# Units of different phases take turns, and GpSimd's third part comes ahead of the residual's sum

## What was changed

The order of the units comes from a list. `ordered()` takes at each place the group whose next unit has the lowest `slot`, among the groups whose unit before lies at least 8 places back (4 for an MLP unit); where none is ready it leaves the place empty. Units of self-attention, cross-attention and MLP, and of neighbouring layers, then stand between one another. An MLP unit's statistics and normalisation move from 6 and 5 steps ahead of its own to one step ahead, its transposes to the head of its own step; the moments get a second buffer. Counts of semaphores and buffers go by the new order. In GpSimd's step the third part of q and k comes before the residual's sum.

```diff
-UNITS = GROUPS * len(PHASES)
+KINDS = len(set(p["kind"] for p in PHASES))
+
+
+CYCLE = KINDS * GROUPS
+GAP = {SELF: 8, CROSS: 8, MLP: 4}
+
+
+def slot(phase, group):
+    layer, kind = divmod(phase, KINDS)
+    pair, second = divmod(group, 2)
+    return CYCLE * layer + 2 * KINDS * pair + ((0, 2), (9, 13), (16, 17))[kind][second]
+
+def ordered():
+
+    order, at, done = [], [None] * GROUPS, [0] * GROUPS
+    while min(done) < len(PHASES):
+        ready = [g for g in range(GROUPS) if done[g] < len(PHASES) and
+                 (done[g] == 0 or len(order) - at[g] >= GAP[PHASES[done[g]]["kind"]])]
+        g = min(ready, key=lambda g: slot(done[g], g), default=None)
+        if g is None:
+            order.append(None)
+            continue
+        at[g] = len(order)
+        order.append((done[g], g))
+        done[g] += 1
+    return order
+
+
+ORDER = ordered()
+UNITS = len(ORDER)
+FIRST, LAST = -6, UNITS + 1
+PLACE = {u: n for n, u in enumerate(ORDER) if u is not None}
...
-        self.number, self.p, self.i = n, PHASES[n // GROUPS], n % GROUPS
+        self.number, (self.phase, self.i) = n, ORDER[n]
+        self.p = PHASES[self.phase]
         self.kind, self.layer = self.p["kind"], self.p["layer"]
         self.T = N if self.kind == SELF else C
         self.attends = self.kind != MLP
         self.turned = self.p["rope"] is not None
-        self.par = n % 2
+        self.par = self.n() % 2
+
+        self.before = PLACE.get((self.phase - 1, self.i))
+        self.opens = all(PLACE[self.phase, g] >= n for g in range(GROUPS))
...
+        self.ahead, self.stat = [u if attending(u) else None for u in (self.ahead, self.stat)]
+        self.mlp = self.now if self.now and not attending(self.now) else None
+        self.nextmlp = self.soon if self.soon and not attending(self.soon) else None
...
+NORMS = [u.number for s in steps(FIRST, LAST) for u in (s.mlp, s.ahead) if u]
+RANK = {n: k for k, n in enumerate(NORMS)}
+NORMED = np.cumsum([sum(u is not None for u in (s.mlp, s.ahead)) for s in steps(FIRST, LAST)]).tolist()
...
-        MV = sb("MV", [N, GB, 2])
+        MV = sb("MV", [N, 2, GB, 2])
...
                 if now:
                     probabilities(s.now, 0)
+                elif s.mlp:
+                    normed(s.mlp)
...
                     negated(s.soon)
                 if s.ahead:
                     normalise(s.ahead)
+                if attending(s.split):
+                    third_part(s.split)
                 if s.old:
                     add(s.old)
-                if attending(s.split):
-                    third_part(s.split)
+                if s.nextmlp:
+                    normalise(s.nextmlp)
...
             def stats(u):
-                n = u.n()
-                wait(dve, "x_ready", n + 1)
+                n = RANK[u.number]
+                wait(dve, "x_ready", u.i + 1 if u.before is None else GROUPS + before("unit", u.before) + 1)
                 wait(dve, "ln_moments", n)
                 for b in range(GB):
                     last = dve.bn_stats(ST[:, b, :], X[:, u.seq(b), :])
                 last.then_inc(S["ln_stats"], 1)
                 wait(dve, "ln_stats", n + 1)
-                wait(dve, "xn_ready", n)
+
+                wait(dve, "xn_ready", n - 1)
                 for b in range(GB):
-                    last = dve.bn_aggr(MV[:, b, :], ST[:, b, :])
+                    last = dve.bn_aggr(MV[:, n % 2, b, :], ST[:, b, :])
                 last.then_inc(S["ln_moments"], 1)
...
                 if scored:
                     maxima(s.next, 2)
+                if s.nextmlp:
+                    stats(s.nextmlp)
                 if s.stat:
                     stats(s.stat)
...
             def m_transpose(u, s):
                 if attending(s.split) and s.split.turned:
                     wait(pe, "rope_parts", 2 * (s.split.n("rope") + 1))
-                elif not attending(s.split):
-                    wait(pe, "xnt_ready", before("unit", s.n + 5))
+                wait(pe, "xnt_ready", RANK[s.mlp.number] + 1 if s.mlp else normed_by(s.n - 1))
+                wait(pe, "mt_ready", u.n("att"))
                 wait(pe, "neg_ready", u.n("att") + 1)
                 pe.transpose(XBM, MHL[:, :, :, :].rearrange("p s a c -> p (s a c)"), IDB[:, :]).then_inc(S["m_psum"], 1)
 
             def normed(u, s):
-                if attending(s.soon):
-                    wait(pe, "mt_ready", s.soon.n("att") + 1)
-                elif attending(s.split) and s.split.turned:
+                rank = RANK[u.number]
+
+                if attending(s.split) and s.split.turned:
                     wait(pe, "rope_parts", 2 * (s.split.n("rope") + 1))
-                else:
-                    wait(pe, "xnt_ready", u.n())
-                wait(pe, "xn_ready", u.n() + 1)
+                wait(pe, "mt_ready", before("att", s.n + (1 if u is s.mlp else 2)))
+                wait(pe, "xnt_ready", rank)
+                wait(pe, "xn_ready", rank + 1)
...
                 now, late, old, soon = [attending(u) for u in (s.now, s.late, s.old, s.soon)]
                 scored = attending(s.next)
+                if s.mlp:
+                    normed(s.mlp, s)
                 if now:
                     shifted(s.now, 0)
```

More of the change, by code:

```diff
@@ L84 @@
 )
-BEFORE = {k: np.cumsum([0] + [int(f(PHASES[n // GROUPS])) for n in range(UNITS)]).tolist() for k, f in SORTS.items()}
+BEFORE = {k: np.cumsum([0] + [int(u is not None and f(PHASES[u[0]])) for u in ORDER]).tolist()
+          for k, f in SORTS.items()}
 def before(sort, n):
@@ L112, in static, with attending @@
 def static(n):
-    return Unit(n) if 0 <= n < UNITS else None
+    return Unit(n) if 0 <= n < UNITS and ORDER[n] is not None else None
+def attending(u):
+    return u is not None and u.attends
 class Step:
@@ L122, in __init__, with normed_by @@
         self.next, self.load, self.split, self.ahead, self.stat = [static(n + k) for k in (2, 3, 4, 5, 6)]
-FIRST, LAST = -6, UNITS + 1
-def attending(u):
-    return u is not None and u.attends
+        self.ahead, self.stat = [u if attending(u) else None for u in (self.ahead, self.stat)]
+        self.mlp = self.now if self.now and not attending(self.now) else None
+        self.nextmlp = self.soon if self.soon and not attending(self.soon) else None
 def steps(lo, hi):
     return [Step(n) for n in range(lo, hi + 1)]
+NORMS = [u.number for s in steps(FIRST, LAST) for u in (s.mlp, s.ahead) if u]
+RANK = {n: k for k, n in enumerate(NORMS)}
+NORMED = np.cumsum([sum(u is not None for u in (s.mlp, s.ahead)) for s in steps(FIRST, LAST)]).tolist()
+def normed_by(n):
+    return NORMED[n - FIRST] if n >= FIRST else 0
 WQ, WK, WV, WO, CQ, CK, CV, CO, W1, W2, WEND = np.cumsum([0, D, D, D, D, D, D, D, D, FF, FF]).tolist()
@@ L386, in normed @@
             def normed(u):
-                wait(act, "xnt_psum", u.n() + 1)
+                rank = RANK[u.number]
+                wait(act, "xnt_psum", rank + 1)
                 for b in range(GB):
-                    row = GB * u.n() + b
-                    last = act.activation(XNT[:, u.number % XBUFS, b * N:b * N + N], XBX[:, b * N:b * N + N],
+                    row = B * u.phase + u.seq(b)
+                    last = act.activation(XNT[:, rank % XBUFS, b * N:b * N + N], XBX[:, b * N:b * N + N],
                                           ACT.Identity, bias=shifts[:, row:row + 1], scale=scales[:, row:row + 1])
@@ L531, in normalise @@
             def normalise(u):
-                n = u.n()
+                n = RANK[u.number]
+                mv = MV[:, n % 2, :, :]
                 wait(pool, "ln_moments", n + 1)
-                pool.tensor_scalar(VE[:, :], MV[:, :, 1], EPSILON[u.p["eps"]], None, ALU.add).then_inc(S["var_eps"], 1)
+                pool.tensor_scalar(VE[:, :], mv[:, :, 1], EPSILON[u.p["eps"]], None, ALU.add).then_inc(S["var_eps"], 1)
                 wait(pool, "var_eps", n + 1)
@@ L539, in normalise @@
                 for b in range(GB):
-                    last = pool.tensor_scalar(XN[:, b, :], X[:, u.seq(b), :], MV[:, b, 0:1], RSTD[:, b:b + 1],
+                    last = pool.tensor_scalar(XN[:, b, :], X[:, u.seq(b), :], mv[:, b, 0:1], RSTD[:, b:b + 1],
                                               ALU.subtract, ALU.mult)
@@ L668, in v_tiles @@
                 wait(dve, "o_psum", 2 * (a - 1))
-                k = u.n("att") // GROUPS
+                k = 2 * u.layer + u.kind
                 v = QKV[0:u.T, :].rearrange("p (b c) -> p b c", b=GB)
@@ L826, in project_v @@
                 for b in range(GB):
-                    src = XNT[:, u.number % XBUFS, b * N:b * N + N] if u.kind == SELF else context(u, b, 1)
+                    src = XNT[:, RANK[u.number] % XBUFS, b * N:b * N + N] if u.kind == SELF else context(u, b, 1)
                     last = mm(QKV[0:u.T, b * D:b * D + D], src, wl(u.layer, weights(u)[2]))
@@ L832, in project_qk @@
                 wq, wk = [wl(u.layer, k) for k in weights(u)[:2]]
```

(8 more changed lines are left out.)

## The computation

```python
x_norm = modulate(_ln(x), shift_a, scale_a)
q, k, v = jnp.split(x_norm @ W_qkv + b_qkv, 3, axis=-1)          # then cut into heads
attn_w = jax.nn.softmax(jnp.einsum('bhqd,bhkd->bhqk', q, k) * scale, axis=-1)
attn_out = jnp.einsum('bhqk,bhkd->bqhd', attn_w, v).reshape(B, N, H)
x = x + gate_a[:, None] * (attn_out @ W_proj + b_proj)
q_c = _ln(x) @ W_qc + b_qc                                       # keys and values from _ln(context)
x = x + (attention(q_c, k_c, v_c) @ W_cproj + b_cproj)
x_norm2 = modulate(_ln(x), shift_m, scale_m)
x = x + gate_m[:, None] * (jax.nn.gelu(x_norm2 @ W_mlp1 + b_mlp1) @ W_mlp2 + b_mlp2)
```

## The kernel as it stood

| | us |
|---|---|
| median of 3 runs (lowest to highest) | 912.09 (898.33 to 915.39) |
| profiled execution, its own time | 904.84 |
| its span | 902.9 |
| TensorE matmul busy | 768.8 (85%) |
| VectorE busy | 558.9 (62%) |
| ScalarE busy | 530.8 (59%) |
| GpSimd busy | 466.1 (52%) |
| granted TensorE clock, mean | 0.943 |

### One profiled run, no edit

How to read it: one execution, slowest core, us unless ns; L and a number is a source line. 1 busy time by engine, 2 the same in 40 slices (tenths; PEclk the granted TensorE clock), 3 DMA queues, 4 the chain that set the end, 5 groups by cost and what they waited for, 6 DMA issues and landing times.

```text
span 902.9 us, 27205 instructions
## 1 busy us (share of the span) xinstructions
PE 768.8 (85%) x10716; PEld 569.3 (63%) x10716; DVE 558.9 (62%) x1424; ACT 530.8 (59%) x940; POOL 466.1 (52%) x761
## 2 busy tenths in 40 slices
PE   1564999999868988998878988889879999999987
PEld 1343766667656766766666766667766655666667
DVE  6663996644327887665258998765347676566521
ACT  0133877655654777678536677567644455677763
POOL 2542775434574656545656544544554354455563
PEclk9999998755999999789989999999999999999999
DMA  9188877750046788670057767761046557678212
GB/s 309 53 190 277 201 186 165 145 116 3 13 119 183 191 181 186 149 156 6 19 148 174 168 150 157 152 146 24 1 106 159 129 128 146 136 165 165 44 28 72
DMA packets 147202, 118.41 MB, mean 131 GB/s; under 512 B 39572, under 2 KB 133093, under 8 KB 146565
## 3 DMA queue, kind: packets, MB, share of 16 engines
q1 hardware_dynamic: 137771, 86.92, 40.1%
q10 hardware_dynamic: 9306, 29.76, 14.4%
HBM read 69.17 MB, written 46.42 MB: 128 GB/s over the span
## 4 chain that ended last, share of the span: by engine, by line
PE 51%; DMA 20%; ACT 8%; DVE 6%; SPq 6%; issue 4%; POOL 4%; ACTq 1%; POOLq 0%; DVEq 0%
DMA QKH<-MT 14%; PE SS L785 12%; PE O L785 11%; PE P L785 8%; PE SC L785 7%; PE QK L785 5%; ACT PR L441 3%; DMA QKH<-parts 3%; DMA parts<-PT 3%; PE P L930 3%; SPq L309 2%; PE P L924 2%; PE XB L816 2%; DVE QKH L597 2%; SPq L315 1%
## 5 line engine op out<-in xcount | busy, mean ns | idle before, releaser
L712 DVE TENSOR_REDUCE MX<-SC 128x8 f32<-128x1024 f32 (+1 forms) x256 | 257.8, 1007 | 152.1 <-PE SC L785 149.0
L441 ACT ACTIVATE PR<-SS 128x1024 f32<-128x1024 f32 (+1 forms) x224 | 227.9, 1018 | 103.7 <-PE SS L785 102.7
L540 POOL TENSOR_SCALAR XN<-X,MV,RSTD 128x128 f32<-128x128 f32 x192 | 157.2, 827 | 10.5 <-PE XB L816 0.5
L785 PE MATMUL SS<-QKH 50*77 50x128 bf16 (+1 forms) x2048 | 111.0, 231 | 51.5 <-DMA QKH<-MT 39.3
L785 PEld LDWEIGHTS SS<-QKH 50*77 50x77 bf16 (+1 forms) x2048 | 67.2, 109 | 117.6 <-issue 56.8
L558 POOL TENSOR_TENSOR X<-X,YT 128x256 f32<-128x256 f32 x96 | 69.7, 726 | 110.2 <-DVE YT L663 62.1
L785 PE MATMUL O<-PR,VXA 77*32 77x128 f32 (+1 forms) x3072 | 118.1, 290 | 3.7 <-ACT PR L441 2.6
L785 PE MATMUL SC<-QKH 48*128 48x77 bf16 (+1 forms) x2048 | 96.8, 218 | 15.9 <-DVE MX L712 9.8
L390 ACT ACTIVATE XNT<-XB,LSH,LSC 128x128 f32<-128x128 f32 x192 | 76.7, 452 | 45.1 <-PE XB L816 44.9
L555 POOL TENSOR_TENSOR YT<-YT,GATE 128x256 f32<-128x256 f32 x56 | 40.7, 726 | 113.1 <-DVE YT L663 73.1
L785 PEld LDWEIGHTS O<-PR,VXA 77*32 77x32 f32 (+1 forms) x3072 | 81.4, 115 | 23.1 <-issue 14.8
(11 more groups left out here) (109 smaller groups left out, 1236.1 us busy)
## 6 DMA issues: line engine op xcount, KB each, us to landing
QKH<-parts SPq DMA_DIRECT2D x64, 384.0 KB, 5.2
QKH<-parts ACTq DMA_DIRECT2D x64, 384.0 KB, 5.5
parts<-PT SPq DMA_DIRECT2D x96, 192.0 KB, 2.8
parts<-PT SPq DMA_DIRECT2D x96, 128.0 KB, 3.2
GATE<-gate_rows SPq DMA_DIRECT2D x56, 128.0 KB, 3.6
parts<-PT SPq DMA_DIRECT2D x96, 64.0 KB, 3.2
W<-in_w SPq DMA_DIRECT2D x4, 1024.0 KB, 8.1
parts<-PT SPq DMA_DIRECT2D x32, 115.5 KB, 3.1
```

Of the source, the lines that this page charges most:

```text
L441: act.activation(dst, SS[0:u.T, :, :], ACT.Exp, **more).then_inc(S["p_ready"], 1)
L540: last = pool.tensor_scalar(XN[:, b, :], X[:, u.seq(b), :], MV[:, b, 0:1], RSTD[:, b:b + 1], ALU.subtract, ALU.mult)
L712: dve.tensor_reduce(dst, SC[:, :, 0:HG * u.T].rearrange("p s (j k) -> p s j k", j=HG), AX.X, ALU.max)\
L785: return pe.matmul(o, l, r, start=start, stop=stop, **more)
```

## Measured

Run time went up by 16.5%.

The changed kernel takes 1052.52 us (median of 4 runs, 1045.44 to 1061.34) against 905.75 us before: ratio 1.165, interval 1.154 to 1.177. It is 147 us slower. The profiled execution of it (1061.34 us) is one of the disturbed ones, some 10 us above the others, so small differences are not read from it.

What follows compares the result with a forecast made beforehand. One long software pipeline, with TensorE nearest its limit in most of it (768.8 us busy of 902.9). 45 us of idle time regained less 13 for late normalisation gives 32 off 904.8, about 873; predicted 875 us, range 842 to 908.

Steps and rivals of the forecast that it cites:

- the strongest counter-case: TensorE waits 1.3 us per MLP unit for late normalisation; table loads delay exponentials, 26 us: 928 us; slower given 0.14.
- The failed step: MLP matmuls fill attention's waits and attention the MLP's; half of 90 us of TensorE idle time returns, 45 us.
- The mis-sized term: TensorE's transposes at the MLP step's head wait for the late normalisation: 0.4 us for each of 32 units, 13 us.
- just fits: Two GpSimd normalisations in one step: one takes 3 us, against 3.50 us idle before the sum in a 10.00 us step.
- The table loads: On ScalarE, some forty more loads of 1283 ns, mostly falling into its idle time.
- The third part's place: On GpSimd, 0.72 us earlier, ahead of the sum: helps the parts' transfer a little, delays the next statistics as much.
- The last layer: The late stretch of layer 3 has no TensorE idle time left, so it has nothing to give.

## Looking back

### Why the prediction was wrong

The prediction was 875 us, 30 us faster than the kernel before; the kernel takes 1052.5, 147 us slower. Not even the strongest counter-case, 928 us, came near.

- **The main cause.** The kernel is a pipeline of steps, and a step's length is set by the chains of the attention work in it, not by the sum of TensorE's work. Scores alternate with VectorE's maxima, and shifted scores (made again with their maxima taken off) with ScalarE's exponentials, four times each; when a step has both, each fills the other's wait (9.75 us before, 10.50 after), and with one of them it is about as long (exponentials alone 8.43 us, scores alone 10.94 after the change). Before, 24 steps had neither and took 5.74 us; after, 5 were left, of 8.39 us, and 55 had one of the two, against 14. The new order alone costs 75 us of the 147: with the MLP's normalisation moved ahead of the residual's sum the phase-by-phase order took 947.8 us and the new order 1023.3. With MLP units in 8 runs of four it took 975.2; three orders with 4, 8 and 20 runs cost about 5 us for each run added. With MLP matmuls worth 106 us of TensorE's busy time left out of the new order it took 1005.5 us, 18 us less (34 when each is set against the kernel before beside it). The clock fell there, but the 35 steps that ran wholly at the higher level in both executions took 298.1 us in place of 305.1, so those matmuls hardly hold the steps.
- **The failed step.** The prediction put MLP matmuls into attention's waits and expected half of 90 us of TensorE's idle time back, 45 us. It took the idle time as a pool that any matmul may fill. The idle time rose from 134.1 to 222.6 us. What fills a wait for an exponential is a block of scores queued right behind it, and the new order took that away: TensorE's waiting for exponentials went from 11.4 to 42.8 us. An MLP unit's matmuls have a few fixed places in the step. The wait for the maxima's transfer, which they were to fill, only fell from 39.3 to 35.2 us; with the normalisation moved ahead of the sum it was even longer in the new order (46.6 us) than in the old one (31.5).
- **The mis-sized term.** That TensorE would wait for the late normalisation was right, and for the reason given (it stands behind the sum on GpSimd). It was put at 13 us, and at 42 us in the counter-case. Measured with the phases in their old order, where besides it only GpSimd's third part has another place, the late normalisation costs 108 us (1014.0 against 905.6; 102 from the lowest executions); moving it ahead of the sum, with its statistics and a second buffer, gives 66 of them back (947.8). The reading that it "just fits" compared GpSimd's work with its idle time in one step. But sum, normalisation, transposes, MLP output and residual close a loop through four queues, and the MLP steps, the very short ones, went from 5.74 to 8.4 us. The fit was read from an attention step of 10.00 us.
- **How the 147 us part.** The normalisation in the unit's own step, even ahead of the sum: 947.8 - 905.75 = 42 us (GpSimd's third part has its new place in it, too). The order on top: 1023.3 - 947.8 = 75.5. The normalisation behind the sum, in that order: 1052.5 - 1023.3 = 29. The parts depend on one another: with the normalisation behind the sum, the order adds only 38 (1052.5 - 1014.0), or 51 from the lowest executions of each (1045.4 and 994.3).
- **What was left out: the clock.** The prediction took every matmul at its old length. TensorE is busy 68 us longer for the same matmuls, at a mean grant of 0.88 for 0.94 from 90 us on. In the new order with the normalisation moved ahead of the sum, leaving out 106 us of MLP busy time lowered the mean grant of the whole span from 0.913 to 0.816. TensorE: Matmul & The Clock Gate of the Trainium skill, in Part 1, says that "the default state is throttled, and activity releases the throttle"; these two runs agree in direction, and the row in the last section shows a stretch that does not. What the clock alone is worth was not isolated.
- **What held.** The table loads, 30 more of 1283 ns, do lie mostly in idle time: without any switch between tables the kernel took 1040.8 us, 12 us less by the medians, within the intervals. The third part's place is worth nothing that can be measured in the new order: 1051.1 us with the sum ahead of it again. The last layer gave nothing back either; it lost: TensorE was busy for all of a 70 us stretch of it before, and for 52.5 of 60 us after, both at the higher clock.
- **Left open.** What holds the 42 us that the normalisation in the unit's own step still costs was not found. The new order ends with three empty places and few units at a time: in its last 116.7 us, with the normalisation ahead of the sum, TensorE is busy 86.8 us, and in the last 116.9 us of the old order, with the same normalisation, 104.3. So some 17 us of the order's 75 may be the drain; no run tried it by itself. The order with runs of four neither leaves places empty nor mixes layers, so the cost for each run is not parted from these two in the new order.

### What to carry to other kernels

In a software pipeline whose engines run fixed queues, read the length of a step by what it holds before mixing its kinds: the idle time of a step is worth something only to work whose place in the queue falls into the wait. If two chains hide each other in one step, an order that parts them makes two steps nearly as long as the one. Work moved later in the pipeline has to be followed round its whole loop through all queues, in the shortest kind of step, since an engine's idle time in a long step says nothing about it.

### What the runs showed of the hardware

The granted clock did not rise with less work: in the new order with the normalisation moved ahead of the sum, the mean grant was 0.816 with most of the MLP's matmuls left out and 0.913 with all of them, and the remaining MLP output matmuls took 390 ns each instead of 346. In the kernel before, a stretch can also be at the lower level while TensorE shows no idle time at all:

```profile
190.00:206.00 16.00, 16.00 (x215) 11.99 (x209) 7.89 (x24) 7.61 (x12) 4.90 (x11) 0.50 0.30 75
```

So a full busy share in such a row does not mean that the clock is up; the two columns have to be read together.

A mean grant over the whole span can also differ by what costs nothing. In the first 90 us, which hold the start, the grant was 1.00 in the profiled execution of the kernel before and 0.70 in that of the changed one, and TensorE was busy for 41.94 and 41.83 us. In the old order with the normalisation moved ahead of the sum it was 0.70 too, in the new order 1.00. Clocks of two executions are better compared from there on.
